# Start-up loads on two queues, the feed-forward of layer 3 in two passes, and the order of totals in top-k attention

### What is the reference?

```python
x = x + tanh(g_xattn[0]) * L0_xattn(layernorm(x), ctx_768, ...)      # needs x, ctx and the layer-0 weights
...
# layer 3, with x_text = layernorm(x)
scores = einsum('bthd,bghd->bhtg', Q, K) / sqrt(DH)                  # 4 heads, 120 keys
topv, topi = top_k(scores, 32)
attn = zeros_like(scores).at[bi, hi, ti, topi].set(softmax(topv))
c_t = einsum('btg,bgd->btd', attn.mean(axis=1), x_vision @ Wv) * text_mask[..., None]
x = layernorm(x_text, g_norm_in, b_norm_in)                          # modulated by scale_in, shift_in of c_t
y = s4d(x, log_dt, A_re, A_im, C_re, C_im, D_skip)                   # a long convolution
y = y * (1.0 + mod_gate * scale_out) + mod_gate * shift_out
xt = x_text + y
h = layernorm(xt, g_ffn, b_ffn)
h = gelu(h @ W1 + b1) @ W2 + b2
return layernorm(xt + h, g_norm_out, b_norm_out)                     # added to x, times tanh(g_xattn[3])
```

### Which lines change?

1. Start: the loads are issued from two queues (x and the layer-0 attention weights from SyncE; small arrays, then the context, from ScalarE), each set with a semaphore of its own that is waited for where it is used. `state_space` comes ahead of the transposes of the contexts. The row statistics of x are made in the block of the transposes. The weights of later layers are issued by SyncE inside the first attention, those of the layer-0 feed-forward by ScalarE at the head of the transposes' block.
2. `attention3`: ScalarE makes the totals of the next tile ahead of the value copy and the FiLM copies; the key, query and score work of the next group is placed elsewhere in the order; ScalarE writes the normalised text (`plain`), and GpSimd adds it to the stored shift: one instruction more on each for each tile.
3. `feed_forward3`: a first pass makes the modulated sum and the statistics of all eight groups in place (VectorE multiplies, GpSimd adds), then an unrolled second pass is staggered by group. Copies with a bias and the last normalise go to ScalarE. The statistics of the new x are made there, so that `norm_stage` doesn't make them any more.

```diff
-        ld, later = sig("loaded"), sig("loaded_later")
-        loads = {ld: 0, later: 0}
+        x_here, ctx_here, small_here, ld, later = (sig(k) for k in ("x_loaded", "ctx_loaded", "small_loaded", "loaded", "loaded_later"))
+        loads = {k: 0 for k in (x_here, ctx_here, small_here, ld, later)}
...
+        def later_loads(sp):
+            for n in (1, 2):
+                attention_weights(sp, n, later)
...
+        def ffn0_loads(act):
+            act.dma_start(l0_gate.rearrange("p (e f) -> p e f", e=E), t["L0_ffn_w_gate"].rearrange("e d f -> d e f")).then_inc(ffn0.sem, 16)
...
-                load(sp, ctx_in, t["ctx_768"].rearrange("b k c -> k b c"), ld)
-                load(sp, x[:, :, :], t["x"].rearrange("b s d -> s b d"), ld)
-                load(sp, gates[:, 0:4], row("g_xattn", 4, P), ld)
...
-                sp.wait_ge(*ld(loads[ld]))
-            ffn0 = sig("ffn0")
...
+                load(sp, x[:, :, :], t["x"].rearrange("b s d -> s b d"), x_here)
+                attention_weights(sp, 0, ld)
 
             @block.scalar
             def _(act):
-                act.wait_ge(*ld(loads[ld]))
...
+                load(act, gates[:, 0:4], row("g_xattn", 4, P), small_here)
+                load(act, gates[:, 4:8], row("g_ffn", 4, P), small_here)
+                load(act, columns[:, 0:1], column("L3_xattn_D_skip"), small_here)
+                load(act, columns[:, 1:2], column("L3_xattn_log_dt"), small_here)
+                for k, name in enumerate(("A_re", "A_im", "C_re", "C_im")):
+                    load(act, s4_in[:, k, :], t[f"L3_xattn_{name}"], small_here)
+                load(act, router2_in[:], t["L2_ffn_router_w"], small_here)
+                load(act, textmask_in[:], t["mask_BxS_bf1"], small_here)
+                load(act, ctx_in, t["ctx_768"].rearrange("b k c -> k b c"), ctx_here)
...
-        with nc.Block() as block:
+
+        def turn_contexts():
+          with nc.Block() as block:
             @block.tensor
             def _(pe):
 
                 pe.transpose(banks[0][:, GK:GK + E], router2_in[:], ident[0:E, 0:E])
                 pe.wait_ge(*masks_ok(1))
+                pe.wait_ge(*ctx_here(loads[ctx_here]))
...
+                ffn0_loads(act)
...
+                dve.tensor_copy(textmask_f[:], textmask_in[:]).then_inc(masks_ok.sem, 1)
                 dve.tensor_reduce(quad[:], idv, AX.XY, ALU.add)
-                dve.tensor_copy(textmask_f[:], textmask_in[:]).then_inc(masks_ok.sem, 1)
+                dve.wait_ge(*x_here(loads[x_here]))
+                for m in range(B):
+                    tile_stats(dve, m)
...
+                dve.wait_ge(*ld(loads[ld]))
                 gated_weights(dve, 0)
-        ctx_in_t.close(NG)
-
+          ctx_in_t.close(NG)
...
+                    act.wait_ge(*small_here(loads[small_here]))
+                    act.activation(gates[:, :], gates[:, :], ACT.Tanh)
...
         state_space()
+        turn_contexts()
...
+                if sync_work is not None:
+                    block.sync(sync_work)
...
                     def queries_keys(g, first=False):
                         if not first:
-                            pe.wait_ge(*v_ok(g * G))
+                            pe.wait_ge(*v_ok(g * G - 1))
...
                             if j + 2 < G:
                                 scores(g, j + 2)
-                            elif more and j == 2:
+                            elif more:
+                                scores(g + 1, j - 2)
+                            if more and j == 1:
                                 queries_keys(g + 1)
-                            elif more:
-                                scores(g + 1, 1)
...
+                        act.activation(plain[u], x_tile(g, j), ACT.Identity, scale=all_rstd[:, bass.ds(n, 1)], bias=text_shift[:, bass.ds(n, 1)])
...
-                            if j != 2 and (more or j + 2 < G):
+                            if more or j + 2 < G:
                                 keep_scores(*ahead(2))
+                            if more and j == 1:
+                                fence_queries(g + 1)
                             act.wait_ge(*m_made(n + 1))
                             act.copy(mixT[j % 2][0:KEYS, :], banks[6][0:KEYS, 0:P]).then_inc(m_ok.sem, 1)
-                            if more and j == 2:
-                                keep_scores(g + 1, 0)
+                            if more or j + 1 < G:
+                                totals(*ahead(1))
...
                             film_kept(g, j)
-                            if more or j + 1 < G:
-                                totals(*ahead(1))
...
-                            if r == 1 and j == 3 and g + 1 < NG:
+                            if r == 1 and j == 2 and g + 1 < NG:
...
+                        pool.tensor_tensor(film_out[:, bass.ds(n, 1), P:2 * P].rearrange("p a d -> p (a d)"),
+                                           film_out[:, bass.ds(n, 1), P:2 * P].rearrange("p a d -> p (a d)"), plain[u], ALU.add)
...
-                    with rounds(dve) as i:
-                        chain = Chain(dve, chain_s, CS, i)
-                        for u in range(2):
-                            g = 2 * i + u
-                            for j in range(G):
-                                dve.tensor_scalar(text[u][:, j, :], x_tile(g, j), all_mean[:, bass.ds(g * G + j, 1)],
-                                                  all_rstd[:, bass.ds(g * G + j, 1)], ALU.subtract, ALU.mult)
-                            chain.then(dve.tensor_tensor(xt[u], y[:, bass.ds(g * G, G), :], film_out[:, bass.ds(g * G, G), 0:P], ALU.mult))
-                            chain.then(dve.tensor_tensor(xt[u], xt[u], film_out[:, bass.ds(g * G, G), P:2 * P], ALU.add))
-                            chain.then(dve.tensor_tensor(xt[u], xt[u], text[u], ALU.add))
-                            norm(chain, i, u, FIRST)
-                            dve.wait_ge(*turned(g + 1))
-                            dve.tensor_scalar(hT[u], turn_bank[u][:, :], columns[:, 2:3], columns[:, 3:4], ALU.mult, ALU.add).then_inc(h_ok.sem, 1)
-                        for u in range(2):
-                            g = 2 * i + u
-                            dve.wait_ge(*m_made(g + 1))
-                            dve.tensor_scalar(mT[u], m_bank[u][:, :], columns[:, 4:5], None, ALU.add).then_inc(m_ok.sem, 1)
-                            dve.wait_ge(*m_turned(g + 1))
-                            dve.tensor_tensor(flat(xt[u]), flat(xt[u]), m_turn_bank[u][:, :], ALU.add).then_inc(m_used.sem, 1)
-                            dve.wait_ge(*m_used(g + 1))
-                            norm(chain, i, u, LAST)
...
+                    def normalise(g):
+                        dve.wait_ge(*rstd_ok(g + 1))
+                        if g >= 2:
+                            dve.wait_ge(*n_turned(g - 1))
                         for j in range(G):
+                            n = g * G + j
+                            ins = dve.tensor_scalar(tiles(normed[g % 2])[:, j, :], y[:, n, :], all_mean[:, n:n + 1], all_rstd[:, n:n + 1],
                                                     ALU.subtract, ALU.mult)
+                        ins.then_inc(n_ok.sem, 1)
+
+                    def residual(chain, g):
+                        dve.wait_ge(*m_turned(g + 1))
+                        dve.tensor_tensor(flat(y_group(g)), flat(y_group(g)), m_turn_bank[g % 2][:, :], ALU.add).then_inc(m_used.sem, 1)
+                        dve.wait_ge(*m_used(g + 1))
+                        chain.then(statistics(g))
+                        stats = all_stats[:, g * G:(g + 1) * G, :]
+                        join_halves(dve, chain, stats, all_moments[:, :, g * G:(g + 1) * G], four(all_mean, g), four(all_spread, g), False)
+
+                    def shifts(g):
+                        dve.wait_ge(*late_rstd(g + 1))
+                        dve.scalar_tensor_tensor(out=four(shift3, g), in0=four(all_mean, g), scalar=-1.0, in1=four(all_rstd, g),
+                                                 op0=ALU.mult, op1=ALU.mult).then_inc(shift3_ok.sem, 1)
+
+                    def update(g):
+                        dve.wait_ge(*xb_ok(g + 1))
+                        dve.wait_ge(*delta_ok(g + 1))
+                        dve.tensor_tensor(x_group(g), x_group(g), delta[g % 2], ALU.add).then_inc(x_ok.sem, 1)
+
+                    def x_stats(g):
+                        dve.wait_ge(*x_ok(g + 1))
+                        for j in range(G):
+                            tile_stats(dve, g * G + j)
+
+                    for g in range(NG):
+                        dve.tensor_tensor(y_group(g), y_group(g), film_out[:, g * G:(g + 1) * G, 0:P], ALU.mult).then_inc(scaled.sem, 1)
+                        if g >= 2:
+                            first_stats(g - 2)
+                    first_stats(NG - 2)
+                    first_stats(NG - 1).then_inc(seen.sem, 1)
+                    dve.wait_ge(*seen(1))
```

(198 more changed lines are left out.)

82 lines of the change are left out of this document (39 added, 43 removed).

### Where does the old version spend its time?

How to read it: one execution, slowest core, us unless ns; L and a number is a source line. 1 busy time by engine, 2 the same in 40 slices (tenths; PEclk the granted TensorE clock), 3 DMA queues, 4 the chain that set the end, 5 groups by cost and what they waited for, 6 DMA issues and landing times. The chain is left out here.

```text
span 2968.9 us, 38284 instructions
## 1 busy us (share of the span) xinstructions
PE 2475.0 (83%) x10966; PEld 1422.8 (48%) x10966; DVE 1552.9 (52%) x4006; ACT 1002.4 (34%) x2038; POOL 1211.1 (41%) x1112
## 2 busy tenths in 40 slices
PE   0799699999999978886979977999999766667555
PEld 0688544444444445554458864444444333337223
DVE  2798522222222289984368854222322588861655
ACT  0455322222222246551235532222222355540111
POOL 0882144444444465542430012444444555540331
PEclk9899799999999989996989988999999866665775
DMA  7000010000000030001200001100111000003001
GB/s 179 1 0 2 3 36 27 26 25 25 25 25 26 13 91 1 0 0 31 85 1 0 0 1 33 33 32 32 32 32 33 3 1 0 0 24 90 0 0 29
DMA packets 67328, 73.84 MB, mean 25 GB/s; under 512 B 13809, under 2 KB 40188, under 8 KB 67228
## 3 DMA queue, kind: packets, MB, share of 16 engines
q1 hardware_dynamic: 64083, 66.51, 8.2%
q10 hardware_dynamic: 3120, 6.29, 0.7%
q0 software_dynamic: 48, 0.13, 0.0%
HBM read 70.29 MB, written 2.62 MB: 25 GB/s over the span
## 5 line engine op out<-in xcount | busy, mean ns | idle before, releaser
L1451 POOL TENSOR_TENSOR big_b<-big_b 128x512 f32<-128x512 f32 x288 | 363.7, 1267 | 463.9 <-PE psum L1353 334.0
L1429 DVE TENSOR_TENSOR big_b<-big_b,psum 128x512 f32<-128x512 f32 x296 | 203.5, 687 | 555.9 <-PE psum L1369 531.6
L1403 ACT ACTIVATE big_b<-psum 128x512 f32<-128x512 f32 x296 | 176.8, 597 | 572.5 <-PE psum L1367 571.9
L1451 POOL TENSOR_TENSOR big_a<-big_a 128x512 f32<-128x512 f32 x192 | 242.6, 1267 | 310.2 <-PE psum L1353 237.7
L1429 DVE TENSOR_TENSOR big_a<-big_a,psum 128x512 f32<-128x512 f32 x200 | 137.6, 688 | 374.7 <-PE psum L1369 362.6
L1353 PE MATMUL psum<-big_b,big_a 128*128 128x512 f32 x512 | 262.6, 595 | 3.7 <-POOL big_b L1451 3.7
L1367 PE MATMUL psum<-xnT,big_a 128*128 (+1 forms) x512 | 262.5, 594 | 1.0 <-DVE big_b L1323 1.0
L1369 PE MATMUL psum<-xnT,big_a 128*128 (+1 forms) x512 | 262.3, 594 | 0.0
L1403 ACT ACTIVATE big_a<-psum 128x512 f32<-128x512 f32 x200 | 119.4, 597 | 387.5 <-PE psum L1367 386.9
L516 POOL TENSOR_TENSOR all_rstd<-all_spread,minus_half 128x4 f32<-128x4 f32 x64 | 65.7, 1074 | 427.0 <-DVE all_spread L475 427.0
L1353 PE MATMUL psum<-big_a,big_b 128*128 128x512 f32 x400 | 205.3, 595 | 3.7 <-POOL big_a L1451 3.5
(11 more groups left out here) (347 smaller groups left out, 4680.0 us busy)
## 6 DMA issues: line engine op xcount, KB each, us to landing
big_b<-expert_weights SPq DMA_DIRECT2D x64, 256.0 KB, 3.1
big_a<-expert_weights SPq DMA_DIRECT2D x64, 256.0 KB, 3.2
big_b<-expert_weights SPq DMA_DIRECT2D x64, 128.0 KB, 3.1
big_a<-kernel_pad SPq DMA_DIRECT2D x8, 1024.0 KB, 10.0
big_a<-in_L_ffn_w_gate_dram ACTq DMA_DIRECT2D x1, 2048.0 KB, 12.3
big_a<-in_L_ffn_w_up_dram ACTq DMA_DIRECT2D x1, 2048.0 KB, 17.5
out_dram<-x SPq DMA_DIRECT2D x8, 256.0 KB, 2.3
big_a<-in_L_ffn_down_w_dram SPq DMA_DIRECT2D x1, 1536.0 KB, 8.3
```

The costliest lines, as they stand in the source:

```text
L1403: act.activation(acted[c % 2], gate_bank[c % 2][:, :], ACT.Silu).then_inc(silu_ok.sem, 1)
L1429: dve.tensor_tensor(product[c % 2], acted[c % 2], up_bank[c % 2][:, :], ALU.mult).then_inc(prod_ok.sem, 1)
L1451: ins = pool.tensor_tensor(hidden[c % 3], product[c % 2], weight[k % RING], ALU.mult)
```

### What were the times without the change?

| What | Value |
|---|---|
| median of 3 runs | 2975.51 us (2972.86 to 2975.61) |
| the profiled execution's own time | 2970.88 us |
| its span | 2968.9 us |
| TensorE busy / VectorE busy | 2475.0 us (83%) / 1552.9 us (52%) |
| ScalarE busy / GpSimd busy | 1002.4 us (34%) / 1211.1 us (41%) |
| start of the attention of layer 0 | 88 us |
| attention3, 2400 to 2450 us: PE / DVE / ACT / POOL busy of 50 us | 34.46 / 40.08 / 25.70 / 29.93 |
| feed_forward3, 2800 to 2850 us: the same | 25.28 / 32.14 / 10.43 / 17.49 |

### What was expected?

The prediction took hand-offs between engines, not one full engine, to bound three places. Gains of 39 (start), 43 (top-k attention) and 44 us (layer-3 feed-forward with its norm) sum to 126: 2975.5 - 126 = 2850 us, range 2820 to 2886.

### Did it help?

Change in run time: -4.5%.

| What | Before | After |
|---|---|---|
| median | 2974.47 us (4 runs) | 2841.89 us (4 runs, 2840.43 to 2842.86) |
| ratio, with its 95% interval | | 0.9554 (0.9538 to 0.9571) |
| span of the profiled execution | 2968.9 us | 2838.7 us |
| mean granted TensorE clock | 0.893 | 0.908 |

What follows compares the result with a forecast made beforehand.

Steps and rivals of the forecast that it cites:

- 39 for the start: Start: with late load issues moved, attention 0 begins at 49 us instead of 88, 39 us less.
- 43 for the top-k attention: Top-k attention: the new order removes most of VectorE's 52.9 us wait for the totals, 43 us less.
- 44 for the feed-forward of layer 3 with the statistics: Layer-3 feed-forward: staggering takes 156.7 us to 117, 40 less; the norm behind it, without its statistics, 4 more.
- the first block end near 15 us: Start: with the late issues moved, the first block of loads was expected to end near 15 us.
- The 4 us set aside for ScalarE's issues: Start: ScalarE's load issues in the block of the transposes were expected to cost about 4 us.
- some 10 us: Top-k attention: TensorE, the mixing chain and one added instruction a tile on ScalarE and GpSimd limit the gain to 43 us.
- 10 us a group: Layer-3 feed-forward, second pass: a staggered group costs what TensorE needs plus stalls, about 10 us; eight groups make 80.
- 20 for the first pass: Layer-3 feed-forward: the first pass over all groups was expected to take 20 us.
- 17 to fill and drain: Layer-3 feed-forward: filling and draining the staggered pass was expected to take 17 us.
- 2.3 for the statistics of the new x in the loop: Layer-3 feed-forward: the norm loses 6.3 us of statistics, which cost little in the loop, for a gain of 4 us.
- the 1.1 us of stalls: Layer-3 feed-forward: stalls in each group, on top of TensorE's 3.8, 3.8 and 1.3 us, together about 10.
- The rival: Layer-3 second pass falls back to serial 20 us a group, added instructions cost 32 us: 3003 us; chance of slower 0.02.

### Why was the prediction right in the sum, and wrong in two of its terms?

The sum forecast was 126 us, for 2850; measured were 132.6, for 2841.9. Three gains were added: 39 for the start, 43 for the top-k attention, 44 for the feed-forward of layer 3 with the statistics. The traces have 42.3, 27.1 and 62.0. That the total came out close was luck: the error of one term, 16 too much, and of another, 18 too little, stood against each other.

**The main cause of the measured gain** is the new order of the layer-3 feed-forward: it and the statistics behind it went from 163.0 to 101.0 us. With the old loop put back, but its normalised text left to the attention, the stage took 152.4 us and the kernel 2895.8 instead of 2841.9. So the two passes with their staggered groups (and the statistics inside them) make 51.4 us, and the text that moved away 10.6. With the three pieces that ScalarE took over (the copy of the hidden input, the output bias, the last normalise) given back to VectorE, but the two passes kept, the stage took 109.2 us: the relief of VectorE is worth 8.2. The other 43 us belong to the two passes and the staggering together; no run takes these two apart. A part of them is TensorE's clock, which the forecast didn't mention: in the old loop TensorE idled up to 15.9 us ahead of each pair of groups and the four hidden products behind that took 24.5 us together at a lowered granted clock (0.64 in one of them), where four of the others take 15.2; the second pass has one such product, of 6.48 us. By these rows I estimate that part at 6.6 us.

**Start: right.** The step was that the transposes waited for the last issue of a load, not for the data (24.7 us landed, 52.0 begun), and that moving late issues away lets the first block end near 15 us. It ended by 10.5 us, and the constants could start at 13.9, when their small arrays were in. The first attention began at 46.0 us instead of the 49 forecast, and the change to the start alone made the kernel 45.0 us faster on its own. The 4 us set aside for ScalarE's issues in the transposes' block cost about 2: its queue was held from 23.2 to 28.9 us, but TensorE's transposes took until 30.7 themselves, and the block, which also holds the statistics now, ended at 33.1, 9.9 us long against 7.9 before.

**Top-k attention: the mechanism was right, its size wrong.** VectorE's wait for the totals did go, from 52.9 to 0.4 us, and with the totals put back in their old place alone it was 52.9 again and the kernel 28.6 us slower. What failed is the step that only TensorE, the mixing chain and the two added instructions would take some 10 us back. What took 25.8 back was an instruction that had cost little: the write of the shares, 128x4, 11.9 us for all 32 tiles before and 37.7 after. Without the wait VectorE reaches it just as GpSimd begins its 1.20 us product, and it then takes 1.22 us instead of 0.23. With GpSimd told to wait for the share first, the write took 0.23 us in every tile, the stage 263.7 us instead of 286.1, and the kernel 2819.3 us instead of 2841.9. That stage is 49.5 us shorter than before, only 3.4 less than the wait of 52.9, so the 10 us that the forecast allowed for were too many, and the collision was the whole of the miss.

The Trainium skill, page "SBUF — State Buffer", section "SBUF: two separate sides", says that GpSimd and some VectorE instructions take one pair of ports for a whole instruction, and that the one that starts later blocks fully; the section "Who interferes with whom" counts tensor_scalar among those that can do so. By that the write should end only when the product it meets has ended, and the traces agree: 1.22 us where both start together, and 1.08 to 1.11 us where the write starts 0.11 to 0.15 us behind the product of 1.20. The reciprocal ahead of it, of 0.17 us, ran while GpSimd was busy with another instruction and lost nothing.

**Feed-forward of layer 3: the mechanism was right, most of its pieces too dear.** Forecast were 10 us a group, 20 for the first pass, 17 to fill and drain, and 2.3 for the statistics of the new x in the loop: 119. Measured: 7.93 to 8.49 a group, at most 68 in all; 16.1 to the spread of the first pass (2670.2 to 2686.3); some 17 for filling and draining, which is what is left (101.0 less 67.9 and 16.1), so it doesn't test that term by itself; nothing for the statistics that can be told apart. 12 of the 18 us are the groups. TensorE's four pieces (3.79, 3.60, 0.66, 0.60) add up to 8.65 us, overlap a little at their edges, and the idle time in a round is 0.34 us: of the 1.1 us of stalls that the forecast put on each group (10 less 3.8, 3.8 and 1.3) a third is there, and TensorE never waits for ScalarE's GELUs in these rounds.

**The rival** named in the forecast, a second pass that falls back to a serial round trip of 20 us a group, shows in no run of the two passes: with VectorE given its old pieces back a group took 9.4 to 9.9 us. Its sum is a little off: 190 us for the stage are 33 more than 156.7, not 34.

### What carries over to other kernels?

When a wait goes away, the instruction behind it moves in time: look at what the other engines run in its new place, and order a long GpSimd instruction behind the small VectorE one that it would hold. Read a loop's new length from the engine that will be full, by its rows of one round, before adding stalls to it. Terms that add up to the measured total prove nothing about the terms: compare the starts of the stages.

### What did the runs show of the hardware?

- A VectorE write of 128x4 elements took 0.23 us alone and 1.22 us when a GpSimd product of 1.20 us started with it; of the pairs that started within 0.01 us, 27 in one trace, GpSimd's instruction kept its 1.20 us in all. In the second pass of the feed-forward the write of the means (128x4) took 1.27 us beside a GpSimd product of 1.27, and 0.17 us in the old loop. What that costs there wasn't tried; TensorE waits 0.34 us a group for VectorE, which leaves little to win. The rows of the kernel after:

```profile
2740.63 1.27 POOL L2077 TENSOR_TENSOR big_a<-big_a 128x512 f32<-128x512 f32 x1 [4.19 <-ACT big_a L2138]
2740.65 1.27 DVE L480 TENSOR_SCALAR all_mean<-all_moments 128x4 f32<-128x4 f32 x1
```

- The issue of a large load can hold its queue: in the kernel after the second issue on SyncE's queue took 6.19 us behind that of x (2 MB), and those on ScalarE's queue beside it 0.3 to 0.7 us each.
- The first hidden product of the layer-3 feed-forward (eight matmuls, 128x512) took 5.49 to 6.69 us at a lowered granted clock (0.64 during the one of 5.73 us) where TensorE had idled ahead of it, and 3.79 us at 1.00.
